# Nine trials and seven ranks in place of eight trials and fifteen ranks, for the widest tiles of a top-k attention

## The diff under test

Tiles 11 to 15 make nine trials, so ten passes with the last one, and only one max over the rest; match_replace and the second max are left out and ranks 1 to 7 are held. The other tiles stay as they were. Counts of semaphores, the constants of the last half step and the squares of the halving variable follow. The order of events gets one pass more in the steps before those tiles.

```diff
+FEW_RANKS = 7
+FINE_FROM = 11
-        passes = [("c", k) for k in range(COUNTS)] if u + 1 < NTB and self.tile(u + 1) else []
+        passes = [("c", k) for k in range(self.counts(u + 1))] if u + 1 < NTB and self.tile(u + 1) else []
+    def fine(self, u):
+        return self.tile(u) >= FINE_FROM
+    def trials(self, u):
+        return TRIALS + self.fine(u)
+    def counts(self, u):
+        return 3 + self.trials(u) + 1
...
-                    link(dve.match_replace(out=rest, in_to_replace=best[:, 0:8], in_values=rest, imm_value=TAKEN))
-                    link(dve.max(out=best[:, 8:16], in_=rest))
+                    r = FEW_RANKS if st.fine(u) else RANKS
+                    if not st.fine(u):
+                        link(dve.match_replace(out=rest, in_to_replace=best[:, 0:8], in_values=rest, imm_value=TAKEN))
+                        link(dve.max(out=best[:, 8:16], in_=rest))
                     for a in range(2):
-                        link(dve.tensor_tensor(picked[:, a, :], is_rank[:], best[:, a:a + RANKS], ALU.mult))
-                    link(dve.tensor_reduce(last2[:], picked[:], AX.X, ALU.add))
+                        link(dve.tensor_tensor(picked[:, a, 0:r], is_rank[:, 0:r], best[:, a:a + r], ALU.mult))
+                    link(dve.tensor_reduce(last2[:], picked[:, :, 0:r], AX.X, ALU.add))
...
-                dve.memset(last_half[:], 0.5 ** (TRIALS + 1)).then_inc(consts_set, 1)
+                for a in range(2):
+                    dve.memset(last_half[:, a:a + 1], 0.5 ** (TRIALS + a + 1)).then_inc(consts_set, 1)
...
-                for k in range(TRIALS + 1):
-                    pool.memset(quarters[:, k:k + 1], (2 if k == TRIALS else 1) * 0.25 ** (k + 1)).then_inc(quarters_set, 1)
+                for k in range(TRIALS + 3):
+                    pool.memset(quarters[:, k:k + 1], 0.25 ** (k + 1) if k <= TRIALS else 2 * 0.25 ** k).then_inc(quarters_set, 1)
```

More of the change, by code:

```diff
@@ L47 @@
 MEAN_OF = 512
-COUNTS = 3 + TRIALS + 1
 RANKS = 15
+FEW_RANKS = 7
+FINE_FROM = 11
 CYCLES = 3
@@ L571, in attention @@
         best = sb("best", [P, 16], FP32)
-        small = iter(range(31))
-        row = sb("small", [P, 31], FP32)
+        small = iter(range(32))
+        row = sb("small", [P, 32], FP32)
         def columns(n):
@@ L580, in attention @@
         rank = columns(1)
-        quarters = sb("quarters", [P, TRIALS + 1], FP32)
-        bends = sb("bends", [P, TRIALS + 1], FP32)
+        quarters = sb("quarters", [P, TRIALS + 3], FP32)
+        bends = sb("bends", [P, TRIALS + 3], FP32)
         is_rank = sb("is_rank", [P, RANKS], FP32)
@@ L602, in attention @@
         at = columns(1)
-        last_half = columns(1)
+        last_half = columns(2)
         minus_t = columns(1)
@@ L669, in foresights, with counted_before @@
         def foresights(u, k):
-            return TRIALS * (sum(1 for v in range(u + 1) if st.tile(v) and st.foresees(v)) - 1) + k
+            return sum(st.trials(v) for v in range(u) if st.tile(v) and st.foresees(v)) + k
+        def counted_before(u):
+            return sum(st.counts(v) for v in range(u) if st.tile(v))
         def nth(u):
@@ L806, in choose @@
                     scores, rest = sc[:, u % 2, 0:n], work[:, 0:n]
-                    dve.wait_ge(counted, COUNTS * nth(u))
+                    dve.wait_ge(counted, counted_before(u + 1))
                     if u >= 1:
@@ L966, in set_range @@
                     n = st.width(u)
-                    pool.wait_ge(counted, COUNTS * (nth(u) - 1) + 3)
+                    pool.wait_ge(counted, counted_before(u) + 3)
                     link(pool.tensor_scalar(exceeds[:], sides[:, 0:2], most(n), None, ALU.is_gt))
@@ L995, in foresee @@
                 def foresee(u, k):
-                    c = foresights(u, k)
+                    c, last = foresights(u, k), st.trials(u)
                     pool.wait_ge(moved, c)
                     pool.wait_ge(foreseen, c)
-                    if k < TRIALS - 1:
+                    if k < last - 1:
                         link(pool.tensor_tensor(ahead[:], minus_t[:], bends[:, k + 1:k + 2], ALU.add))
                     link(pool.tensor_scalar(slope[:], side[:, k % 2:k % 2 + 1], bends[:, k:k + 1], half_slope[:, 0:1], ALU.mult, ALU.add))
-                    if k < TRIALS - 2:
+                    if k < last - 2:
                         pool.tensor_scalar(half_slope[:], slope[:], 0.5, None, ALU.mult).then_inc(foreseen, 1)
-                    elif k == TRIALS - 2:
-                        pool.tensor_scalar(half_slope[:], slope[:], 0.5, bends[:, TRIALS:], ALU.mult, ALU.add).then_inc(foreseen, 1)
+                    elif k == last - 2:
+                        pool.tensor_scalar(half_slope[:], slope[:], 0.5, bends[:, last + 1:last + 2], ALU.mult, ALU.add).then_inc(foreseen, 1)
                     else:
@@ L1035, in sum_heads @@
                                                base=0, pattern=[[-1, P]], channel_multiplier=1).then_inc(causal_done, 1)
-                for k in range(TRIALS + 1):
-                    pool.memset(quarters[:, k:k + 1], (2 if k == TRIALS else 1) * 0.25 ** (k + 1)).then_inc(quarters_set, 1)
-                pool.wait_ge(quarters_set, TRIALS + 1)
+                for k in range(TRIALS + 3):
+                    pool.memset(quarters[:, k:k + 1], 0.25 ** (k + 1) if k <= TRIALS else 2 * 0.25 ** k).then_inc(quarters_set, 1)
+                pool.wait_ge(quarters_set, TRIALS + 3)
                 for e in st.dots(0) + st.dots(1):
@@ L1049, in _ @@
                             set_range(u + 1)
-                        elif e[0] == "c" and 4 <= e[1] < COUNTS - 1 and st.foresees(u + 1):
+                        elif e[0] == "c" and 4 <= e[1] < st.counts(u + 1) - 1 and st.foresees(u + 1):
                             foresee(u + 1, e[1] - 3)
@@ L1120, in trial @@
                         link(act.activation(v[:], side[:, 0:1], ACT.Identity, bias=v[:, 0:1], scale=0.5 ** (k + 1)))
-                    if k == TRIALS:
-                        link(act.activation(v[:], v[:], ACT.Identity, bias=last_half[:, 0:1]))
+                    if k == st.trials(u):
+                        link(act.activation(v[:], v[:], ACT.Identity, bias=last_half[:, int(st.fine(u)):int(st.fine(u)) + 1]))
                     link(act.activation(at[:], v[:], ACT.Identity, bias=curve[:, 1:2], scale=curve[:, 0:1]))
@@ L1128, in count @@
                     n = min(st.width(u) - P, MEAN_OF) if k == 2 else st.width(u)
-                    c = COUNTS * (nth(u) - 1) + k
+                    c = counted_before(u) + k
                     if k == 0:
                         act.wait_ge(causal_done, nth(u))
-                        act.wait_ge(consts_set, 4)
-                    if k == COUNTS - 1 and u >= 1:
+                        act.wait_ge(consts_set, 5)
+                    if k == st.counts(u) - 1 and u >= 1:
                         act.wait_ge(bias_done, u)
@@ L1147, in count @@
                     else:
-                        ins = act.activation(above[:, 0:n] if k == COUNTS - 1 else off, scores, ACT.Sign, bias=minus_t[:, 0:1],
+                        ins = act.activation(above[:, 0:n] if k == st.counts(u) - 1 else off, scores, ACT.Sign, bias=minus_t[:, 0:1],
                                              accum_out=f[:, u % 2:u % 2 + 1], saturate=False)
```

## What the kernel has to compute

```python
dots = jnp.einsum('bthd,bsd->bths', qi, ki)                       # 4 heads of 64
idx_scores = (jax.nn.relu(dots) * wi[:, :, :, None]).sum(axis=2)
masked_scores = jnp.where(causal[None], -jnp.inf, idx_scores)
_, top_idx = jax.lax.top_k(masked_scores, 128)
allow = zeros(...).at[..., top_idx].set(True)
scores = jnp.einsum('bthd,bshd->bhts', q, k) / jnp.sqrt(16.0)
scores = jnp.where(allow[:, None], scores, -jnp.inf)
out = jnp.einsum('bhts,bshd->bthd', jax.nn.softmax(scores, axis=-1), v)
```

## Baseline

| | |
|---|---|
| median of 3 runs | 2183.75 us (2182.96 to 2189.13) |
| the profiled execution's own time | 2190.8 us |
| its span | 2189.0 us |
| TensorE matmul busy | 1744.0 us, 80% |
| VectorE busy | 1580.2 us, 72% |
| ScalarE busy | 1450.5 us, 66% |
| GpSimd busy | 717.9 us, 33% |
| mean granted TensorE clock | 0.904 of full speed |

### Its profile

One profiled execution on the slowest core, in us unless ns is written; L12 is line 12 of the kernel. 1 busy time (PEld: TensorE's weight loads), 2 busy tenths in 40 slices (PEclk: granted clock), 3 DMA queues, 4 the chain that ended last, 5 costly groups with the idle time before them and its releaser, 6 DMA issues. The chain is left out here.

```text
span 2189.0 us, 28650 instructions
## 1 busy us (share of the span) xinstructions
PE 1744.0 (80%) x8844; PEld 651.6 (30%) x8844; DVE 1580.2 (72%) x3338; ACT 1450.5 (66%) x2602; POOL 717.9 (33%) x1098
## 2 busy tenths in 40 slices
PE   7994457877788888886887778787888889958995
PEld 4552112232223222231223223222322232224332
DVE  6662567878897888955776887888678868755555
ACT  3441888878776868475887888875678738835441
POOL 5663334433553451032443443355444000000000
PEclk9997559789998999998998879998999999988997
DMA  3538421000000000013235001000000000021002
GB/s 113 174 120 159 75 29 36 10 21 20 10 10 21 18 28 10 3 28 49 40 39 112 11 19 32 11 10 9 22 1 1 1 13 9 1 61 37 0 1 77
DMA packets 81738, 78.90 MB, mean 36 GB/s; under 512 B 10368, under 2 KB 77568, under 8 KB 81456
## 3 DMA queue, kind: packets, MB, share of 16 engines
q1 hardware_dynamic: 81584, 77.05, 15.3%
HBM read 47.87 MB, written 28.57 MB: 35 GB/s over the span
## 5 line engine op out<-in xcount | busy, mean ns | idle before, releaser
L861 DVE CUSTOM_DVE_ANT_0 work<-ring,work 128x1024 bf16<-128x1024 f32 (+7 forms) x768 | 669.7, 908 | 146.7 <-PE ring L1280 143.6
L1062 ACT ACTIVATE prob<-ring 128x1024 f32<-128x1024 f32 (+3 forms) x552 | 475.7, 884 | 279.4 <-PE ring L1206 275.0
L1204 PE MATMUL ring<-Q,K 99*128 99x512 bf16 (+3 forms) x1280 | 428.0, 365 | 79.5 <-ACT prob L1062 25.5
L1280 PE MATMUL ring<-K,Q 96*128 96x512 bf16 (+3 forms) x1264 | 363.8, 378 | 122.5 <-DVE mx L861 54.6
L1023 POOL TENSOR_TENSOR sc<-sc,relu 128x512 f32<-128x512 f32 (+3 forms) x234 | 271.1, 1158 | 323.4 <-DVE relu L850 187.9
L1206 PE MATMUL ring<-maskT,hide 128*128 128x512 fp8e4 x960 | 340.6, 363 | 0.0
L1148 ACT ACTIVATE unread<-sc,small 128x256 fp8e4<-128x256 f32 (+14 forms) x240 | 301.1, 1255 | 13.4 <-POOL small L987 6.0
L1223 PE MATMUL pO<-prob,V 128*32 128x512 f32 (+3 forms) x2208 | 267.7, 559 | 17.2 <-ACT prob L1062 14.7
L1280 PEld LDWEIGHTS ring<-K,Q 96*128 96x128 bf16 x1264 | 91.7, 100 | 456.4 <-DVE mx L861 192.3
L1193 PE MATMUL ring<-kiT,qi_t 64*128 64x512 f32 (+3 forms) x624 | 178.6, 653 | 59.4 <-DMA qi_t<-qi_scratch 34.3
L1204 PEld LDWEIGHTS ring<-Q,K 99*128 99x128 bf16 x1280 | 123.0, 101 | 339.7 <-ACT prob L1062 103.3
(11 more groups left out here) (185 smaller groups left out, 2357.7 us busy)
## 6 DMA issues: line engine op xcount, KB each, us to landing
qk_parts<-stage SPq DMA_DIRECT2D x16, 768.0 KB, 7.4
K<-qk_parts SPq DMA_DIRECT2D x48, 256.0 KB, 10.2
Q<-qk_parts SPq DMA_DIRECT2D x192, 64.0 KB, 2.4
xn<-x_dram SPq DMA_DIRECT2D x8, 512.0 KB, 7.0
qi_scratch<-qi SPq DMA_DIRECT2D x8, 512.0 KB, 3.1
xg<-x_dram SPq DMA_DIRECT2D x8, 512.0 KB, 4.2
x_scratch<-xg SPq DMA_DIRECT2D x8, 512.0 KB, 3.0
x<-x_scratch SPq DMA_DIRECT2D x8, 512.0 KB, 5.4
```

What stands on the lines that cost most here:

```text
L861: dve.tensor_tensor_reduce(out=junk[:, c % 2, 0:w], in0=view(key, w), in1=bias[:, k * PW:k * PW + w], scale=1.0, scalar=-3.0e38, op0=ALU.a ...
L1062: act.activation(prob_at(u, j, p)[:, :, c0:GW], ring[slot][:, :, c0:GW], ACT.Exp, scale=float(DK) ** -0.5).then_inc(taken["exp"], 1)
L1204: mm = pe.matmul(r[:, a, c0:GW], keys(g, h, j * P, P), Q99[g % 2][:, h, c0:GW], start=True, stop=later)
L1280: mm = pe.matmul(r[:, c // 512, 0:cw], Q99[g % 2][0:KR, h, t * P:(t + 1) * P], (first_keys[:, h, :] if u == NT else keys(g, h, k * PW + c, ...
```

## A guess before measuring

No single engine was taken to bound the choosing in tiles 11 to 15; VectorE, TensorE and ScalarE share it. The sum was 2184 - 5 (removal and trial, net) + 150 (two long ways), about 2330 us, range 2170 to 2490.

## Measured

The edit cost 2.9% of the run time.

| | before | changed |
|---|---|---|
| median, us | 2185.65 (2182.96 to 2189.13, 4 runs) | 2248.02 (2244.25 to 2254.71, 4 runs) |
| ratio, 95% interval | | 1.0289, 1.027 to 1.0307 |
| span of the profiled execution, us | 2189.0 | 2246.4 |
| VectorE / ScalarE busy, us | 1580.2 / 1450.5 | 1541.0 / 1473.9 |
| mean granted TensorE clock | 0.904 | 0.897 |

The change costs 62 us (2248.02 - 2185.65). VectorE has 39 us less to do and ScalarE 23 us more, as the diff says. The lines of VectorE on the row of scores in the changed kernel, by line, min/median/max ns, are these; they answer to the earlier trace rows.

The account below looks back on a forecast made before the run.

Parts of the forecast that it names:

- a branch of sixteen rounds: Choosing in tiles 11 to 15: 16 times a max and a match_replace, some 75 us per tile with its waits.
- the added trial's own work: On ScalarE, a sign, a move, a pass and the reading of its sum: 2.8 us each, some 26 us.
- The side: Whole kernel: slower than before, given a chance of 0.76, against 0.14 faster and 0.10 within 0.3%.
- its largest term: Choosing in tiles 11 to 15: ranks above 7 send two of ten tiles the long way, 150 us.
- The removal: On VectorE, a match_replace and a max less, 44 us in ten tiles, much of it becoming slack.
- three passes of 2.00 us: ScalarE beside choosing at width 2048: these and eight exponentials of 1.02 us, about 14 us in all.
- its other outcome: All ranks within 7, no tile goes the long way, about a third of 44 us gained: 2172 us; faster had 0.14.
- the 5 us forecast for the two together: Choosing in tiles 11 to 15: removal and added trial together give minus 5 us net.

## Afterwards

### Why the prediction was wrong

The kernel takes 2248 us, 62 us more than before, and the prediction said 2330 us by two tiles taking a branch of sixteen rounds.

- **The main cause.** One pass more in the evenly spaced plan moved every pass against the pieces of index scores. GpSimd's small step of the search, which ScalarE needs for its next guess, came to stand too short a time after 5 us of head sums. ScalarE waits 85.2 us for GpSimd instead of 32.6, up to 4.9 us at once; TensorE's index scores then wait 29.8 us instead of 3.0 for the buffers that ScalarE has not read. It is shown from both sides: eight trials with nothing removed, the passes placed as the change places them, took 2247 us; the changed kernel with only that step moved ahead of the head sums in GpSimd's list took 2185 us, the time of before. The same move in the kernel before gave only 6 us (2180 us), so the 63 us are no general gain of it. The prediction counted the added trial's own work and put the shift of the other passes at nothing, without a reason. The diff showed it, in the line that builds the passes from their number.
- **The side was right, for a reason that doesn't hold.** The other step that failed is its largest term: one row in 500 with a rank beyond 7, so a miss in about one tile of four, two of ten tiles in the branch and 150 us. No tile missed: the trace has none of the branch's instructions and no choosing longer than 14.2 us. All 1280 rows of the ten tiles lay within seven ranks and without a tie at the picked place. The estimate took bell-shaped scores, an even spread of keys in the bracket and no row of the trace; how the ranks are spread in truth was not measured, so which of its assumptions failed stays open. It may be none: by its own figure 1280 rows without a miss had a chance of about 0.08 (0.998 to the power of 1280). That the kernel came out slower, as forecast, was luck. Both large terms, 150 us for misses and nothing for the order, were wrong, and the sum missed the measured 62 us by 84 us while the range held it.
- **The removal: right to call it slack.** The prediction counted 5 us gained by the removal and the added trial together, most of the removal's 44 us being slack. With the removal alone the kernel took 2186.8 us against 2186.2 (ratio 1.0001, 0.9981 to 1.0022). VectorE was busy 40 us less and waited 37 us more for the check (17.9 to 55.2 us), which stands on TensorE behind the attention pairs of the step. This was argued ahead, and the trace agrees: 4.08 us of idle VectorE at width 2048, where 4.7 us were taken out. One reading in the argument was wrong: it put three passes of 2.00 us beside choosing at width 2048. Those passes stand beside the choosing of the tile before, 1920 wide; beside tile 15, the last of a batch, there is none, and the eight pairs alone hold the check back. And its other outcome, 2172 us with no miss, lets through 12 us (2183.75 - 2172), a quarter of the 44 and not the third it named (that would be 2169 us).
- **The ninth trial: about right.** ScalarE's busy time rose by 23 us, forecast 26, and with GpSimd's step moved ahead nine trials with the removal took 2185 us and eight trials without it 2189 us with the passes placed the same way, near the 5 us forecast for the two together and inside the spread of the runs. So trial and removal together are free if the trial is placed well. With every other pass where it stood before the change and the ninth trial pressed between the last two, the same work took 2214.6 us, 28 us more than before: in the last of those steps ScalarE never stands, and the added pass costs its own 3 us.

The Trainium skill, "Trainium Architecture — The Big Picture", section "Inside one NeuronCore", states that each engine has its own instruction stream, that they run in parallel and that they synchronize only through semaphores. The trace agrees: in a stall of 4.92 us in the changed kernel a ready step of 0.9 us waited behind 5 us of head sums in GpSimd's own stream while ScalarE stood idle for it, and a swap in its stream alone was worth 63 us (2248.02 - 2185.07).

### What to carry to other kernels

When a plan spaces events by their number, adding one shifts all; write both orders out and look, on every engine that takes its order from the plan, at what now stands ahead of a small step that others wait for. Put such a step ahead of bulk work in its engine's list. Work taken from an engine beside a rendezvous is worth only what the other side of the rendezvous leaves: read the idle time in front of the check, and what stands ahead of it, first.

### What the runs showed that was not expected

- The total of a wait doesn't price it. Taking 24 us of ScalarE's waits for GpSimd's step from the kernel before (32.6 to 8.8 us, the longest 3.1 us) gave 6 us. With eight trials and the passes placed as the change places them, taking 49 us of them (66.7 to 18.0 us, the longest 4.9 us) gave 58 us (2247.0 to 2188.6). In the one stall of the changed kernel that was followed, at 594 to 606 us of its trace, ScalarE's 4.92 us outlast the ring of three buffers between TensorE and its readers, and run on through TensorE (4.17 us) and VectorE (4.75 us) back to GpSimd (4.78 us). That the length against the buffers makes the difference everywhere is a reading and was not tested.
- That stall costs clock, too. The changed kernel around it, by windows (start:end, us, busy us of PE, PEld, DVE, ACT and POOL, then the granted TensorE clock):

```profile
592.00:597.00 5.00, 4.36 (x23) 1.08 (x21) 4.81 (x10) 2.21 (x4) 4.25 (x5) 1.00 0.00 0
597.00:602.00 5.00, 0.83 (x5) 0.23 (x5) 2.12 (x6) 2.83 (x5) 3.40 (x8) 0.89 0.00 2
602.00:604.00 2.00, 2.00 (x5) 0.50 (x6) 0.00 (x0) 1.94 (x3) 0.00 (x0) 0.50 0.03 8
604.00:608.00 4.00, 4.00 (x17) 0.99 (x16) 2.55 (x4) 1.21 (x4) 2.28 (x2) 0.54 0.00 0
608.00:612.00 4.00, 2.72 (x15) 1.05 (x15) 3.47 (x9) 0.18 (x1) 3.38 (x7) 1.00 0.01 2
```

TensorE is busy 0.83 of the 5 us ahead of 602. By then the granted clock is at 0.50 of full speed, the lower of its two levels (1.2 of 2.4 GHz), and TensorE works at it for between 5 and 6 us (the 0.54 from 604 to 608 mixes the two levels); a matmul of 384 columns takes 0.53 us there instead of 0.33. The Trainium skill, "TensorE: Matmul & The Clock Gate", section "What's actually happening", states that the throttled state is the default and that activity releases it. The trace agrees: 1.00 before the stall, 0.50 at its end and behind it, 1.00 again from 608 on. Over the whole kernel, the same 8844 matmuls kept TensorE busy 1744.0 us before, 1756.7 us in the changed kernel and 1726.7 us in it with GpSimd's step moved ahead, at mean granted clocks of 0.904, 0.897 and 0.913.
